# Attention and expert block: the opening reordered, keys staged in two lots, twelve projections moved into steps 0 to 3

## The edit

The prologue projects `k` 0 and 1, `x` 0 and 1, one `q`, then `k` 2 and 3. The keys of the first group are staged in two lots: the first 402 columns, then the rest; the staging of `q` and of the rest is divided between the queues of SyncE and ScalarE. The order of a step's fills is turned, so that the first 8 need the first lot alone. Weights for K and Q are loaded in halves, and V's weights and later input chunks are issued later. The prologue has 40 fills instead of 42 and keeps `q` 1 to 3, `x` 2 and 3, and V; the normalization and projection of chunks 2 and 3 (4 `x`, 4 `q`) and 4 `k` move into steps 0 to 3, through banks of `ps_b` that ScalarE empties in turn with the exponentials. Six matmuls on a constant tile are put at TensorE's start.

```diff
-LEAD = 10
+LEAD = 8
...
+        if (s, k) in LN_PLACES:
+            row.append(("ln", LN_PLACES[s, k]))
+        if (s, k) in LATE_PLACES:
+            row.append(("late", LATE_PLACES[s, k]))
         full += done == STEPS * FILLS
-        if shifts < STEPS and (done >= FILLS * (shifts + 1) + 4 or full == 3):
+        if shifts < STEPS and (done >= FILLS * (shifts + 1) + 3 or full == 2):
             row.append(("s", shifts))
             shifts += 1
...
-LATER = ([(kind, 2 + a) for kind in "xq" for a in range(2)] + [("v", k) for k in range(KT)]
-         + [(kind, 2 * c + a) for c in range(2, NC) for kind in "xq" for a in range(2)]
-         + [("k", KC + j) for j in range(KC)])
+FIRST = [("k", 0), ("k", 1), ("x", 0), ("x", 1), ("q", 0), ("k", 2), ("k", 3)]
+LATER = [("q", 1), ("x", 2), ("x", 3), ("q", 2)] + [("v", k) for k in range(KT)] + [("q", 3)]
 COST = {"v": 2, "x": 1, "q": 4, "k": 3}
-FIRST = [("k", 0), ("x", 0), ("x", 1), ("k", 1), ("q", 0), ("q", 1), ("k", 2), ("k", 3)]
+LN_PLACES = {(0, 0): 2, (0, 12): 3}
+LATE_PLACES = {(0, 2): ("x", 4), (0, 3): ("x", 5), (0, 5): ("q", 4), (0, 7): ("q", 5),
+               (1, 2): ("x", 6), (1, 3): ("x", 7), (1, 5): ("q", 6), (1, 7): ("q", 7),
+               (2, 2): ("k", KC), (2, 8): ("k", KC + 1), (3, 2): ("k", KC + 2), (3, 8): ("k", KC + 3)}
+LATE = list(LATE_PLACES.values())
 def prologue_order():
-    out = [("stats", 0), ("norm", 0)]
+    out = [("stats", 0)]
     for what in FIRST:
         out.append(("p", what))
-        if what[0] != "x":
+        if what[0] != "x" and what != ("k", 1):
             out.append(("lo", what))
-    for c in range(1, NC):
-        out += [("stats", c), ("norm", c)]
+        if what == ("k", 0):
+            out.append(("norm", 0))
+        if what == ("x", 1):
+            out.append(("lo", ("k", 1)))
+    out += [("stats", 1), ("norm", 1)]
     later, spent, total = list(LATER), 0, sum(COST[kind] for kind, _ in LATER)
     for f in range(FILLS + LEAD):
         out.append(("a", f))
-        while later and spent * (FILLS - 2) <= (f + 1) * total:
+        while later and spent * (FILLS + LEAD - 2) <= (f + 1) * total:
             what = later.pop(0)
             spent += COST[what[0]]
             out.append(("p", what))
     out = [("s", 0)]
     for row in rows:
         for token in row:
-            if token[0] == "s":
+            if token[0] in ("s", "late"):
                 out.append(token)
             elif token[0] == "b":
                 out += [("b", token[1], 2 * half + token[2]) for half in range(2)]
 P_FILLS = [token[1] for token in ORDER if token[0] == "p"]
 PRO_AT = {what: n for n, what in enumerate(P_FILLS)}
-LATE_AT = {what: n for n, what in enumerate(token[1] for token in ORDER if token[0] == "lo" and token[1] not in FIRST)}
+P_BEFORE = sum(token[0] == "p" for token in ORDER[:ORDER.index(("s", 0))])
+P_BANK = [n % 4 if n < P_BEFORE else 3 for n in range(len(P_FILLS))]
+P_PREV = [max((i for i in range(n) if P_BANK[i] == P_BANK[n]), default=None) for n in range(len(P_FILLS))]
+LATE_AT = {what: n for n, what in enumerate([token[1] for token in ORDER
+                                             if token[0] == "lo" and token[1] not in FIRST]
+                                            + [what for what in LATE if what[0] in "kq"])}
 FULLS = 3
 RING_AT = {item: r for r, item in enumerate(ring_order(SLOTS))}
...
-            return pr // FILLS, pr % FILLS // (QT * KC), pr // KC % QT, pr % KC
+            return pr // FILLS, pr // QT % 2, pr % QT, pr % FILLS // (2 * QT)
...
+            if what in LATE:
+                return b_emptied, RING_AT["late", what] + 1
...
+        def stage_k(eng, g, staged, first, last, halves=(0, 1)):
             a = g // 2
-            for part in parts:
-                eng.wait_ge(k_high, KC * (a + 1))
-                if part:
-                    eng.wait_ge(*((late_low, LATE_AT["k", 2 * KC - 1] + 1) if a else (k_low, KC)))
+            cols = slice(KJ0[first], KJ0[last] + KJW[last])
+            for part in range(2):
+                eng.wait_ge(*(low_at if part else high_at)(("k", KC * a + last)))
                 for half in halves:
                     lane = HALF * (g % 2) + 32 * half
                     for r in range(3):
                         if K_PARTS[r] == part:
-                            eng.dma_start(k_stack[HALF * half + D * r:HALF * half + D * (r + 1), g % 2, :, :].bitcast(F32),
-                                          k_part[part][lane:lane + 32, a, :].bitcast(F32)).then_inc(k_staged, 16)
-        def stage_q(eng, s):
+                            eng.dma_start(k_stack[HALF * half + D * r:HALF * half + D * (r + 1), g % 2, :, cols].bitcast(F32),
+                                          k_part[part][lane:lane + 32, a, cols].bitcast(F32)).then_inc(staged, 16)
...
             g, c = s // NC, s % NC
             for part in range(2):
-                eng.wait_ge(q_high, 2 * c + 2)
-                if part:
-                    eng.wait_ge(*((late_low, LATE_AT["q", 2 * c + 1] + 1) if c else (q_low, 2)))
-                for half in range(2):
+                eng.wait_ge(*(low_at if part else high_at)(("q", 2 * c + g // 2)))
+                for half in halves:
                     lane = HALF * (g % 2) + 32 * half
                     for r in range(3):
                         if Q_PARTS[r] == part:
...
             sp.dma_start(x_in[:, 0:QT, :], x_chunks[0]).then_inc(x_loaded[0], 16)
             for j in range(KC):
                 sp.dma_start(ctx_in[:, :, KJ0[j]:KJ0[j] + KJW[j]],
                              ctxT[:, :, KJ0[j]:KJ0[j] + KJW[j]]).then_inc(ctx_loaded[j], 16)
-            for c in range(1, NC):
-                sp.dma_start(x_in[:, QT * c:QT * (c + 1), :], x_chunks[c]).then_inc(x_loaded[c], 16)
...
-            stage_q(sp, 0)
             sp.wait_ge(key_ones[0][0], 1)
-            stage_k(sp, 0, halves=(0,))
+            sp.wait_ge(key_ones[0][1], 1)
+            stage_k(sp, 0, k0_staged[0], 0, 0)
+            stage_q(sp, 0, halves=(0,))
+            stage_k(sp, 0, k0_staged[1], 1, KC - 1, halves=(0,))
+            sp.dma_start(wq_s[:, :, P:C], wq[:, :, P:C]).then_inc(wq_loaded[1], 16)
+            sp.dma_start(wk_s[:, :, P:C], wk[:, :, P:C]).then_inc(wk_loaded[1], 16)
+            for c in range(2, NC):
+                sp.dma_start(x_in[:, QT * c:QT * (c + 1), :], x_chunks[c]).then_inc(x_loaded[c], 16)
             sp.dma_start(wo_s[:, :, :], wo).then_inc(wo_loaded, 16)
             sp.dma_start(bo_s[:, :], bo.partition_broadcast(P)).then_inc(wo_loaded, 16)
             sp.wait_ge(consts_made, 1)
             sp.dma_start(gates[:, 0:1], g_x.partition_broadcast(P)).then_inc(wo_loaded, 16)
             sp.dma_start(gates[:, 1:2], g_f.partition_broadcast(P)).then_inc(wo_loaded, 16)
             stage_q(sp, 1)
-            sp.wait_ge(k_staged, 6 * 16)
             for half in range(2):
                 sp.wait_ge(key_ones[1][half], 1)
-            stage_k(sp, 1)
-            for s in range(2, NC):
-                sp.wait_ge(q_staged[s % 2], 6 * 16)
-                stage_q(sp, s)
+            stage_k(sp, 1, k_staged, 0, KC - 1)
...
+                if 2 <= s + 2 < NC:
+                    sp.wait_ge(q_staged[s % 2], 6 * 16)
+                    stage_q(sp, s + 2)
...
+            def low_late(what):
+                hi, lo, _ = parts_of(what)
+                i = LATE_AT[what]
+                pool.wait_ge(*high_at(what))
+                nc.gpsimd.tensor_tensor(lo, full[:, i % FULLS, 0:width(what)], hi.bitcast(F32),
+                                        ALU.subtract).then_inc(late_low, 1)
...
-            for s in range(1, STEPS):
-                shift_of(s)
+            for row in SLOTS:
+                for token in row:
+                    if token[0] == "s":
+                        shift_of(token[1])
+                    elif token[0] == "ln":
+                        rstd1_of(token[1])
+                        norm1(token[1])
+                    elif token[0] == "late" and token[1] in LATE_AT:
+                        low_late(token[1])
...
-            act.dma_start(wk_s[:, :, :], wk).then_inc(wk_loaded, 16)
-            act.dma_start(bk_s[:, :], bk).then_inc(wk_loaded, 16)
-            act.dma_start(wq_s[:, :, :], wq).then_inc(wq_loaded, 16)
-            act.dma_start(bq_s[:, :], bq).then_inc(wq_loaded, 16)
-            act.dma_start(wv_s[:, :, :], wv).then_inc(wv_loaded, 16)
-            act.dma_start(bv_s[:, :], bv.partition_broadcast(P)).then_inc(wv_loaded, 16)
-            act.wait_ge(wk_loaded, 32)
-            act.wait_ge(wq_loaded, 32)
+            act.dma_start(wk_s[:, :, 0:P], wk[:, :, 0:P]).then_inc(wk_loaded[0], 16)
+            act.dma_start(bk_s[:, :], bk).then_inc(bk_loaded, 16)
+            act.dma_start(wq_s[:, :, 0:P], wq[:, :, 0:P]).then_inc(wq_loaded[0], 16)
+            act.dma_start(bq_s[:, :], bq).then_inc(bq_loaded, 16)
+            act.wait_ge(bk_loaded, 16)
+            act.wait_ge(bq_loaded, 16)
...
```

(119 more changed lines are left out.)

## The computation

```python
xn = layernorm(x)                              # x: 2048 x 256
q, k, v = xn @ Wq.T + bq, ctx @ Wk.T + bk, ctx @ Wv.T + bv    # ctx: 1601 x 256
attn = softmax(q_h @ k_h.T * 16 ** -0.5)       # 16 heads
x = x + tanh(g_x) * (concat(attn @ v_h) @ Wo.T + bo)
h = layernorm(x)
shared = (silu(h @ sg.T) * (h @ su.T)) @ sd.T
probs = softmax(h @ router.T); cw = top-2 of 8, renormalized
expert_out = sum_e cw[e] * (silu(gate_e(h)) * up_e(h)) @ down_e.T
x = x + tanh(g_f) * (expert_out + sigmoid(h @ shared_gate.T) * shared)
```

## Where the time went without the edit

| | us |
|---|---|
| median of 3 runs (lowest to highest) | 898.72 (896.97 to 900.81) |
| time of the profiled execution | 905.27 |
| its span in the profile | 903.5 |
| busy: TensorE, VectorE, ScalarE, GpSimd | 852.6, 678.2, 568.4, 163.4 |

### Profiler output for the unedited kernel

How to read it: one execution, slowest core, us unless ns; L and a number is a source line. 1 busy time by engine, 2 the same in 40 slices (tenths; PEclk the granted TensorE clock), 3 DMA queues, 4 the chain that set the end, 5 groups by cost and what they waited for, 6 DMA issues and landing times.

```text
span 903.5 us, 17291 instructions
## 1 busy us (share of the span) xinstructions
PE 852.6 (94%) x6804; PEld 472.1 (52%) x6804; DVE 678.2 (75%) x984; ACT 568.4 (63%) x1060; POOL 163.4 (18%) x178
## 2 busy tenths in 40 slices
PE   5498999999999999999999999998789999999998
PEld 2253334444444444444444444443358888888887
DVE  5367669999999999999999999956426666576564
ACT  2134458888888888888888888895432332432422
POOL 6844000000000000000000000034322332423232
PEclk9599559999999999999999999998589999999999
DMA  7551000000140000220000341000010200100000
GB/s 229 67 73 36 1 1 19 14 8 20 25 50 20 20 3 19 47 30 19 19 5 16 105 155 42 2 3 1 1 70 1 70 25 1 70 23 0 24 1 24
DMA packets 18731, 30.68 MB, mean 34 GB/s; under 512 B 3552, under 2 KB 10976, under 8 KB 18656
## 3 DMA queue, kind: packets, MB, share of 16 engines
q1 hardware_dynamic: 17648, 28.11, 12.5%
q10 hardware_dynamic: 1008, 1.53, 0.8%
HBM read 11.88 MB, written 2.10 MB: 15 GB/s over the span
## 4 chain that ended last, share of the span: by engine, by line
PE 84%; DVE 6%; ACT 3%; issue 3%; DMA 2%; SPq 1%; POOL 1%; DVEq 0%; POOLq 0%
PE ps_o L1039 26%; PE ps_a L999 15%; PE ps_b L1024 15%; PE ps_a L1133 12%; PE ps_b L1153 6%; PE ps_b L982 1%; PE ps_b L986 1%; ACT probs L671 1%; DMA k_stack<-k_part 1%; DVE xn L816 1%; ACT attention_out L644 1%; DVE piece_max L761 1%; PE ps_b L954 1%; DVE dw_hi L793 1%; PE ps_o L982 1%
## 5 line engine op out<-in xcount | busy, mean ns | idle before, releaser
L761 DVE TENSOR_REDUCE piece_max<-ps_a 128x2 f32<-128x800 f32 (+1 forms) x512 | 485.9, 989 | 79.9 <-PE ps_a L999 78.0
L671 ACT ACTIVATE probs<-ps_b 128x512 f32<-128x512 f32 (+1 forms) x832 | 450.7, 595 | 93.9 <-PE ps_b L1024 74.5
L1039 PE MATMUL ps_o<-probs,v_all 128*32 128x256 f32 (+1 forms) x3328 | 278.9, 407 | 5.4 <-ACT attention_out L644 5.2
L999 PE MATMUL ps_a<-k_stack,q_stack 48*128 48x400 f32 (+1 forms) x1024 | 212.3, 411 | 17.2 <-DMA k_stack<-k_part 13.8
L1024 PE MATMUL ps_b<-q_stack,k_stack 50*128 50x512 f32 (+1 forms) x832 | 196.6, 455 | 0.0
L999 PEld LDWEIGHTS ps_a<-k_stack,q_stack 48*128 48x128 f32 x1024 | 99.6, 191 | 134.6 <-issue 72.7
L1039 PEld LDWEIGHTS ps_o<-probs,v_all 128*32 128x32 f32 (+1 forms) x3328 | 68.2, 110 | 126.2 <-issue 72.3
L1024 PEld LDWEIGHTS ps_b<-q_stack,k_stack 50*128 50x128 f32 (+1 forms) x832 | 90.1, 188 | 82.6 <-ACT probs L671 75.0
L512 POOL CAST shift_parts<-neg_max 128x16 bf16<-128x16 f32 x16 | 4.1, 254 | 498.2 <-DVE neg_max L753 498.2
L565 POOL TENSOR_TENSOR hidden_lo<-hidden,hidden_hi 128x512 fp32r<-128x512 f32 x48 | 62.4, 1301 | 155.9 <-ACT hidden_hi L691 155.9
L700 ACT ACTIVATE silu<-ps_a 128x512 f32<-128x512 f32 x48 | 28.7, 598 | 98.0 <-PE ps_a L1133 97.9
(11 more groups left out here) (173 smaller groups left out, 796.4 us busy)
## 6 DMA issues: line engine op xcount, KB each, us to landing
q_stack<-q_part SPq DMA_DIRECT2D x96, 64.0 KB, 2.2
k_stack<-k_part SPq DMA_DIRECT2D x21, 200.1 KB, 7.5
outT<-attention_out SPq DMA_DIRECT2D x4, 1024.0 KB, 6.2
x_in<-in_x SPq DMA_DIRECT2D x4, 512.0 KB, 10.0
gu<-in_gu SPq DMA_DIRECT2D x2, 1024.0 KB, 8.0
x_again<-in_x SPq DMA_DIRECT2D x4, 512.0 KB, 4.1
result<-res SPq DMA_DIRECT2D x16, 128.0 KB, 1.7
dw<-in_dw SPq DMA_DIRECT2D x2, 512.0 KB, 10.3
```

What stands on the lines that cost most here:

```text
L671: nc.scalar.activation(probs[0:KW[k], m % 2, h, :], ps_b[0:KW[k], r % BANKS, :], ACT.Exp, scale=SCALE).then_inc(b_emptied, 1)
L761: nc.vector.reduce_max(piece_max[:, s % 2, :, QT * w + t, j], ps_a[:, at_:at_ + 2, 0:KPW[j]], axis=AX.X).then_inc(a_reduced, 1)
L999: last = mm(ps_a[:, 2 * (pr % 2) + half, 0:KPW[j]], q_stack[rows, s % NC, w, t * P:(t + 1) * P], k_stack[rows, s // NC % 2, w, KP0[j]:KP0[ ...
L1039: last = mm(ps_o[VW * h:VW * (h + 1), cols], v_all[0:KW[k], s // NC, k, h, :], probs[0:KW[k], m % 2, h, cols], start=(k == n == 0), stop=( ...
```

## Measured

Run time went up by 1.0%.

| | before | after |
|---|---|---|
| median of 20 runs, us (lowest to highest) | 898.30 (889.46 to 909.52) | 906.29 (897.46 to 912.35) |
| ratio, 95% interval | | 1.0102 (1.0069 to 1.0135) |
| span of the profiled execution, us | 903.5 | 899.4 |

A forecast was written before the change was run, and what follows sets the result against it. The prediction saw operand waits, then TensorE at half clock, with the new prologue paced by VectorE. Prologue minus 32, given back 20, clock minus 10: minus 22, 877 us, 862 to 894 in 8 of 10 cases.

The forecast's parts named there:

- What the move costs: Steps 0 to 3, where TensorE is full: 16 us for twelve projections, 1 for two score tiles, about 3 for waits given back.
- What the opening gains: Prologue: it ends near 63 us instead of 95, minus 32 us.
- a first score at 22 us: Start of the prologue: about 22 us instead of 33.47, by staging a quarter of the keys first, over two queues.
- 37 us for 40 score tiles at VectorE's pace: Prologue after the first score: 40 score tiles paced by VectorE take about 37 us (36.64 us in the profile before).
- 4 us of waits: Prologue after the first score: waits add only 4 us to VectorE's 37 us.
- way to the other side: Prologue wholly at half clock, ending near 93 us; old half-clock stretch stays, 20 us given back; about 916 us; slower 0.08.
- The half clock: Stretch from 88 to 132 us, costing some 18 to 21 us: may vanish or move; half taken, minus 10 us.

## Looking back

### Why the prediction was wrong

"Opening" is the time up to the first exponential, "half clock" a granted clock of 0.50 (1.2 GHz).

**The main cause.** The kernel became slower because twelve projections were moved from the opening, where a good part of their TensorE time was hidden, into steps 0 to 3, where TensorE is busy 97 to 100% of the time and all of it counts. With these projections and their normalization put back, and all else of the change kept, the kernel took 890.7 us instead of 906.3, 0.9952 of the kernel before (0.9917 to 0.9986) instead of 1.0102. In the two profiles the move shortens the opening by 9.2 us (first exponential at 82.3 instead of 91.5 us) and lengthens steps 0 to 3 by 21.2 us (157.8 instead of 136.6). The difference, 12.0 us, is that of the spans. At the same half clock the move costs some 6 us (an estimate, worked out in the paragraph on the clock below); the rest of the difference is half clock that comes with it.

**What the move costs: right.** The prediction gave 20 us back to steps 0 to 3: 16 for the projections, 1 for two score tiles, 3 for waits. They grew by 17.8 us against a profile of the kernel before with about the same half clock in these steps. Where the clock was full the projections cost their own time and no more: two transposed inputs and two query projections lengthened step 1 by 5.0 us (1.2 and 3.9 are their durations), four key projections lengthened steps 2 and 3 by 6.1 us (6.2). No wait for banks came on top there.

**What the opening gains: wrong, and this is the step that failed.** The prediction put the end of the opening at 63 us instead of 95: a first score at 22 us, then 37 us for 40 score tiles at VectorE's pace and 4 us of waits. The first score came at 23.3 us and VectorE was busy for 38.6 us from there, both as forecast, but the first exponential came only at 82.3 us: minus 13 us instead of minus 32. The term that failed is the 4 us of waits: VectorE stood idle for 20 of the 59 us, 10 of them ahead of the second tile. The prediction treated the opening as one rate behind one wait, and it is a row of operands, each of which comes just in time:

- The projection right behind the first score tile waited 7.6 us for the second half of its weights, whose load the change had put behind the staging, and then took 3.75 us at half clock. The second tile came at 35.0 us; of the 10 us won at the first tile, 5.5 were left.
- With these weights loaded early, the second tile came 7.7 us sooner, but the first exponential only 1.1 us, and the kernel took 909.5 us, no less. The next operand, the normalized second chunk, was finished by GpSimd at 31.9 us, and from 28 us to the end of the opening the mean clock was 0.72 instead of 0.86.
- The first shift (the maxima put in as an added row) waits for GpSimd, 3.0 us with TensorE without work and VectorE idle for most of it.
- Between these waits VectorE sets the pace: with filler matmuls that held the clock at 0.99, the opening still ended at 80.2 us, VectorE busy 23.2 of the 25 us from 45 to 70. So TensorE work taken out of the opening could not shorten it by as much as it weighs: 16.4 us went out, 9.2 came back, and about 11 where the clock was held.

The early weights and the fillers were not run together; how far the opening can shrink with both stays open. The way to the other side that the prediction named, an opening at half clock throughout that ends near 93 us, is not what ran either: its mean clock was 0.86 from the second tile on, and it ended at 82.3.

**The half clock: no gain.** The prediction took 10 us off for it, half of a stretch of 44 us at clock 0.51 behind the opening. That stretch was at the long end: in a second profile of the same kernel it lasted 27 us. Behind the opening the changed kernel's profile has some 17 us at half clock in steps 0 and 1, as much as that second profile (18). Over all runs it has no less half clock but more: 88.6 us in the median run against 78.7, by the mean clock, which at about 0.4 us for each would cost some 4 us (an estimate). Part of it comes with the move: VectorE computes the statistics of the late chunks between the maxima that TensorE waits for (1.7 us each time), and in the changed kernel's profile TensorE stood for 1.3 us behind the second of them and the clock fell, at 127.7 us, for 6.8 us. It fell at this place in all three profiles with the late statistics and in none of the five without. With the statistics alone put back into the opening, step 1 took 37.9 us at full clock instead of 40.6, and the kernel 901.2 us, 4 to 5 us less, which is at the edge of the noise. The rest, some 10 us, goes with the projections.

**Is the clock the cause?** In part. Set to the same 80 us at half clock by a slope of 0.41 (the runs of most of these kernels give 0.38 to 0.44; an estimate, from mean times), the kernel before comes to 896.5 us, the changed kernel to 902.8, and the kernel with the twelve projections put back to 896.4. So some 6 us of the loss are the moved work, whatever the clock, and the rest goes with more half clock; and the changed opening without the move is, at the same half clock, no faster than the kernel before: its gain goes with its having less (67 us in the median run). Such a slope does not price half clock in the opening: held up there by fillers, the clock did not shorten the kernel (906.5 us), though its median run has 13 us less at half clock; there VectorE and the waits set the pace. How much half clock an order of work draws could not be foretold: the early weights gave 108 us of it beside the late projections and 57 us without them. What sets that is open.

**The sum.** Forecast: minus 32, plus 20, minus 10. Measured between two profiles with about the same half clock (79 us before, 76 after): minus 13, plus 18, and 2 us behind step 3, so 6 us longer, as the runs set to the same half clock have it. The remaining 2 to 4 of the measured 8 to 10 us fit the additional half clock of the median run; no run shows that part by itself. Without the move the rest of the change comes out ahead: 890.7 us, and 886.3 us (0.9899 of the kernel before, 0.9861 to 0.9938) with Q's weights loaded early as well.

### What to carry to other kernels

Work moved out of a stretch with several limits into one where its engine is full pays back less than its duration and costs all of it; before such a move, ask for both stretches which engine is full, and take from the first only what the second limit there leaves uncovered (here 9 to 11 of 16 us). An operand made early is worth no more than the one needed next, so list the operands of the first ten instructions with their arrival times before counting the first as a gain. Where the runs of one kernel scatter with the granted clock, one profile's half-clock stretch is a draw and not a price; compare kernels at the same half clock before calling a difference the work's.

### What the runs showed of the hardware

One program's runs on one chip scatter by 1.4% together with the granted clock: 29 runs of the kernel before took 890.0 to 902.9 us at mean clocks of 0.965 to 0.947, about 0.4 us for each us at 1.2 GHz instead of 2.4.

The clock stayed at 0.50 long after TensorE was busy again: from 88 to 132 us in the first profile of the kernel before TensorE was busy 42.64 of 44 us at a mean clock of 0.51. The Trainium skill, "TensorE: Matmul & The Clock Gate", section "HAM oscillation — how this bites in real kernels", tells of waits between bursts of matmuls that bring the clock down; that agrees with the wait of 7.57 us at 23.73 us in the changed kernel, during which the clock fell to 0.50. By the Trainium skill's same page, section "What's actually happening", sustained work brings the full clock back soon; the 44 us here differ, and the measurement decides.

A wait of 1.3 us was followed by half clock as well: in three profiles TensorE stood that long once between stretches of full work, and the clock was at 0.50 within 2.5 us of its end, for 6.8 us in the changed kernel. In the opening of the changed kernel full clock did not help: 0.99 instead of 0.86 moved its end by 2.1 us and the time of the kernel not at all (906.5 and 906.3 us).
